# First phase of a deformable convolution on one core: zero columns written as 96 rows and one apart, square root behind the loop, loads of x ahead of table writes, last block's transposes first

## The edit

The border columns of each table, 97 rows of 2 KB each, are written as 96 rows and then one row cut into 16 pieces of 128 bytes; so each table has five zero writes in place of three. In image 0, SyncE loads the x of block i + 2 ahead of block i's table write, except in the last two blocks; the row buffer is given back (`free_rows`) ahead of the wait for the differences, in all images. The square root, and the chain of small VectorE operations around it, move from behind block 1 to behind block 9. The last block of image 0 transposes all its rows ahead of its convolutions. TensorE's first block waits for `sel` alone and only where it is used, no longer for all small loads at the start.

```diff
+            def free_rows(n, i):
                 a = i + n * BPI
-                t = table_v[n]
-                sp.wait_ge(differed, a * DIFFS + DIFFS)
-                sp.sem_inc(let_go, 1)
                 if not first_of_all(n, i):
                     sp.wait_ge(table_written, a * 16)
                 if isinstance(i, int) and i == 1:
                     sp.wait_ge(edge_written, 16 * (n + 1))
                 sp.sem_inc(rows_free, 1)
+            def write_table(n, i, par):
+                a = i + n * BPI
+                t = table_v[n]
+                sp.wait_ge(differed, a * DIFFS + DIFFS)
+                sp.sem_inc(let_go, 1)
...
             def pass_block(n, m, i, par, load):
-                if m is not None:
-                    store(m, i, 0)
+                if n is not None:
+                    free_rows(n, i)
+                if m is None:
+                    at_end = isinstance(i, int) and i >= BPI - 2
+                    if at_end:
+                        write_table(n, i, par)
+                    x_free(n, i)
+                    load()
+                    if not at_end:
+                        write_table(n, i, par)
+                    return
+                store(m, i, 0)
...
                 for col in (0, TW - 1):
-                    sp.dma_start(t[col, :, :, :].rearrange("y d c -> y (d c)"), zeros[0:TH, :]).then_inc(padded, 16)
+                    sp.dma_start(t[col, 0:H, :, :].rearrange("y d c -> y (d c)"), zeros[0:H, :]).then_inc(padded, 16)
+                    sp.dma_start(t[col, H, :, :].rearrange("d (a c) -> (d a) c", a=8),
+                                 zeros[0:16, 0:C // 8]).then_inc(padded, 16)
...
# ScalarE
+            with act.Fori(1, BPI // 2 - 1) as pair:
+                early(pair)
             act.wait_ge(setup_step, 1)
             nc.scalar.activation(bn_t[:, 1, :], bn_t[:, 0, :], ACT.Sqrt).then_inc(bn_root, 1)
-            with act.Fori(1, BPI // 2) as pair:
-                early(pair)
+            early_one(BPI - 2, 0)
+            early_one(BPI - 1, 1, VISITS)
...
# VectorE
-            dve.wait_ge(loaded_small, 16 * 8)
+            dve.wait_ge(loaded_small, 16 * 7)
...
             early(0)
+            with dve.Fori(1, BPI // 2 - 1) as pair:
+                early(pair)
...
             take_block(0, 0)
-            with dve.Fori(1, BPI // 2) as pair:
-                early(pair)
+            early_one(BPI - 2, 0)
+            early_one(BPI - 1, 1, VISITS)
...
# TensorE
-            pe.wait_ge(loaded_small, 16 * 8)
-            def early(a, par):
+            def early(a, par, first_turns=3):
                 await_rows(a, par)
-                turn_rows(a, par, range(3), xt_early)
+                turn_rows(a, par, range(first_turns), xt_early)
                 convolve(a, par, 0, zo_early)
                 convolve(a, par, 1, zo_early)
+                pe.wait_ge(loaded_sel, 16)
                 sum_taps(a, 0, zo_early[0])
-                turn_rows(a, par, range(3, VISITS), xt_early)
+                if first_turns < VISITS:
+                    turn_rows(a, par, range(first_turns, VISITS), xt_early)
                 sum_taps(a, 1, zo_early[1])
...
-            early(BPI - 1, 1)
+            early(BPI - 1, 1, VISITS)
```

More of the change, by code:

```diff
@@ L136, in build @@
         loaded_small = sem("loaded_small")
+        loaded_sel = sem("loaded_sel")
         loaded_w = sem("loaded_w")
@@ L208, in first_of_all @@
                 return isinstance(i, int) and n == 0 and i == 0
+            def free_rows(n, i):
+                a = i + n * BPI
+                if not first_of_all(n, i):
+                    sp.wait_ge(table_written, a * 16)
+                if isinstance(i, int) and i == 1:
+                    sp.wait_ge(edge_written, 16 * (n + 1))
+                sp.sem_inc(rows_free, 1)
             def write_table(n, i, par):
@@ L215, in write_table @@
                 sp.sem_inc(let_go, 1)
[L216 to L220, removed]
                 sp.dma_start(t[1:1 + W, ds(i * ROWS + 1, ROWS), :, :],
@@ L255, in pass_block @@
                     load()
-                if m is not None:
-                    store(m, i, 1)
+                store(m, i, 1)
             def pass_image(n, m):
@@ L285, in _ @@
             load_middle(0, 1, 1)
-            sp.dma_start(sel[:, :], sel_in).then_inc(loaded_small, 16)
+            sp.dma_start(sel[:, :], sel_in).then_inc(loaded_sel, 16)
             sp.dma_start(boff[:, :], b_off.rearrange("(a n) -> a n", a=1).broadcast_to([P, NOFF])).then_inc(loaded_small, 16)
@@ L307, in _ @@
             sp.wait_ge(edge_written, 16 * N)
-            sp.wait_ge(padded, 16 * 3 * N)
+            sp.wait_ge(padded, 16 * 5 * N)
         @block.gpsimd
@@ L317, in _ @@
                 nc.gpsimd.memset(v[:, :, :], 0.0).then_inc(filled, 1)
-            pool.wait_ge(padded, 16 * 3 * N)
+            pool.wait_ge(padded, 16 * 5 * N)
             pool.wait_ge(w_turned, W_BANKS)
@@ L431, in _, with early_one @@
             act.sem_inc(carried, 1)
+            def early_one(a, par, first_turns=3):
+                for v in range(first_turns):
+                    copy_rows(a, par, v, xt_early)
+                for part in range(2):
+                    shift_partials(a, part, zo_early[part])
+                for v in range(first_turns, VISITS):
+                    copy_rows(a, par, v, xt_early)
+                carry_rows(a, par)
+                sigmoid(a)
             def early(pair):
                 for par in range(2):
[L436 to L444, removed]
+                    early_one(pair * 2 + par, par)
             act.wait_ge(x_loaded[0], 32)
@@ L574, in _, with early_one @@
                 vt[0][:, 0, 0:HALVES * TAPS * NOFF].rearrange("p (g x n) -> p g x n", x=3, n=NOFF)).then_inc(woff_copied, 1)
-            dve.wait_ge(loaded_small, 16 * 8)
+            dve.wait_ge(loaded_small, 16 * 7)
+            def early_one(a, par, first_turns=3):
+                for u in range(first_turns - 1):
+                    difference(a, par, u)
+                take_offsets(a, 0, zo_early[0])
+                for u in range(first_turns - 1, DIFFS):
+                    difference(a, par, u)
+                take_offsets(a, 1, zo_early[1])
+                for k in range(MATH):
+                    coordinate(a, k)
             def early(pair):
                 for par in range(2):
[L580 to L588, removed]
+                    early_one(pair * 2 + par, par)
             nc.vector.tensor_tensor(grid[:, :, :], grid[:, :, :],
```

## The program it belongs to

```python
# N, CIN, COUT, H, W = 4, 256, 256, 96, 96; K = 9
om = conv3x3(x, w_off) + b_off
off_x, off_y, mask = om[:, 0:K], om[:, K:2*K], sigmoid(om[:, 2*K:3*K])
sy = off_y + ky + gy
sx = off_x + kx + gx
val = bilinear_sample(x, sy, sx) * mask          # four corners, zero outside the image
out = einsum('nckhw,ock->nohw', val, w)
inv = gamma * rsqrt(var + EPS)
out = relu(out * inv + (beta - mean * inv))
```

## The kernel as it stood

| what | value |
|---|---|
| time, median of 3 runs | 4285.62 us (4284.46 to 4291.15) |
| profiled execution, its own time | 4286.55 us |
| its span | 4284.7 us |
| PE busy | 3655.1 us (85%) |
| DVE busy | 3135.2 us (73%) |
| ACT busy | 2252.8 us (53%) |
| POOL busy | 2903.3 us (68%) |
| q0 (gathers), share of 16 DMA engines | 82.9% |
| q1 (all that SyncE issues) | 10.1% |
| first gather begins | 257.99 us |

### Its profile

How to read it: one execution, slowest core, us unless ns; L and a number is a source line. 1 busy time by engine, 2 the same in 40 slices (tenths; PEclk the granted TensorE clock), 3 DMA queues, 4 the chain that set the end, 5 groups by cost and what they waited for, 6 DMA issues and landing times.

```text
span 4284.7 us, 61670 instructions
## 1 busy us (share of the span) xinstructions
PE 3655.1 (85%) x14742; PEld 2245.0 (52%) x14742; DVE 3135.2 (73%) x6059; ACT 2252.8 (53%) x4295; POOL 2903.3 (68%) x2600
## 2 busy tenths in 40 slices
PE   4878889888888888888988888888888888888888
PEld 2545555555555555555555555555555555555555
DVE  1357777777777777777867777777777888888887
ACT  2445555555555555555555555555555555555555
POOL 0046767767676777777777777677667777777775
PEclk7889999999999999999999999999999999999999
DMA  3579999999999999999999999999999999999998
GB/s 106 154 260 381 354 352 366 354 383 369 346 358 368 379 362 343 378 365 363 359 348 381 367 345 370 357 372 359 341 376 359 382 407 394 387 394 406 378 410 346
DMA packets 456950, 1518.75 MB, mean 354 GB/s; under 512 B 49057, under 2 KB 74657, under 8 KB 456361
## 3 DMA queue, kind: packets, MB, share of 16 engines
q0 software_dynamic: 373248, 1359.12, 82.9%
q1 hardware_dynamic: 83396, 156.98, 10.1%
HBM read 1399.51 MB, written 115.62 MB: 354 GB/s over the span
## 4 chain that ended last, share of the span: by engine, by line
issue 27%; DMA 25%; PE 20%; POOL 11%; DVE 10%; ACT 3%; SPq 2%; POOLq 1%; DVEq 0%; ACTq 0%
DMA corners<-corner_table,idx_cur 25%; POOL corners L334 11%; PE acc L688 11%; DVE val L546 5%; PE zo L644 5%; DVE corners L537 4%; PE vt L677 2%; PE xt L658 1%; ACT val L381 1%; PE acc L644 1%; DVE trow L485 1%; SPq L299 1%; POOLq L332 1%; SPq L297 1%; ACT zc L356 0%
## 5 line engine op out<-in xcount | busy, mean ns | idle before, releaser
L334 POOL DMA_INDIRECT corners<-corner_table,idx_cur x2592 | 2901.4, 1119 | 1359.1 <-issue 981.1
L537 DVE SCALAR_TENSOR_TENSOR corners<-corners,wts_cur 128x512 f32<-128x512 f32 x2592 | 1943.0, 750 | 727.1 <-DMA corners<-corner_table,idx_cur 531.2
L688 PE MATMUL acc<-val_c,w_cko 128*128 128x384 f32 x6912 | 2465.2, 503 | 0.0
L381 ACT ACTIVATE val<-corners,wts_cur 128x256 f32<-128x256 f32 x2592 | 1245.1, 506 | 1055.4 <-DVE corners L537 1005.9
L688 PEld LDWEIGHTS acc<-val_c,w_cko 128*128 128x128 f32 x6912 | 1304.2, 198 | 762.5 <-issue 95.3
L546 DVE SCALAR_TENSOR_TENSOR val<-corners,wts_cur,val 128x256 f32<-128x256 f32 x2592 | 1241.6, 479 | 225.3 <-ACT val L381 220.2
L677 PE MATMUL vt<-ident,val 128*128 128x128 f32 x5184 | 893.8, 286 | 543.7 <-DVE val L546 541.6
L677 PEld LDWEIGHTS vt<-ident,val 128*128 128x128 f32 x5184 | 602.0, 143 | 935.7 <-DVE val L546 733.1
L388 ACT COPY val_c<-vt 128x768 f32<-128x768 f32 x864 | 687.3, 795 | 319.9 <-PE vt L677 318.1
L644 PE MATMUL zo<-xbuf,woff_c 128*96 128x384 f32 x1008 | 378.0, 503 | 0.0
L350 ACT COPY trow<-xt 96x512 f32<-96x512 f32 (+1 forms) x210 | 113.4, 540 | 361.1 <-PE xt L658 360.9
(11 more groups left out here) (55 smaller groups left out, 432.1 us busy)
## 6 DMA issues: line engine op xcount, KB each, us to landing
corner_table<-trow SPq DMA_DIRECT2D x48, 1536.0 KB, 17.2
corners<-corner_table,idx_cur POOLq DMA_INDIRECT x2592, 8.2
out<-out_sb SPq DMA_DIRECT2D x96, 384.0 KB, 7.6
xbuf<-in_x SPq DMA_DIRECT2D x80, 384.0 KB, 18.2
xbuf<-in_x SPq DMA_DIRECT2D x4, 864.0 KB, 13.2
xbuf<-in_x SPq DMA_DIRECT2D x4, 672.0 KB, 20.7
corners<-in_L_conv_w SPq DMA_DIRECT2D x2, 1152.0 KB, 8.0
corner_table<-zeros SPq DMA_DIRECT2D x8, 194.0 KB
```

The costliest lines, as they stand in the source:

```text
L334: nc.gpsimd.indirect_dma_start(out=corners[:, slot, j, :], out_offset=None, in_=tables[m], in_offset=bass.IndirectOffsetOnAxis(ap=idx_cur[ ...
L381: nc.scalar.activation(val[s % 2][:, j, :], corners[:, slot, j, 0:C], ACT.Copy, scale=wts_cur[par][:, col:col + 1]).then_inc(product, 1)
L537: nc.vector.scalar_tensor_tensor(rows[:, :, 0, :], rows[:, :, 1, :], wts_cur[par][:, col:col + 1], rows[:, :, 0, :], ALU.mult, ALU.add).th ...
L688: mm = nc.tensor.matmul(acc[oh][:, 0:GPIX], w_cko[:, half * TAPS + tap, oh * P:(oh + 1) * P], val_c[s % 2][:, half, :], start=(tap == 0 an ...
```

## Forecast, written ahead of the run

The first 65 us were taken as bound by SyncE's queue, with DMA kept busy behind the first gather. 46 + 2.5 + 5.5 = 54 us off 4285.6 gave 4231.6 us, predicted as 4232, range 4223 to 4243 us.

## On the chip

Faster: a run takes 1.7% less time than it did.

The changed kernel takes 4210.68 us (median of 4 runs, 4204.38 to 4215.90) against 4287.28 us for the kernel before (4284.46 to 4291.15): 76.6 us less, a ratio of 0.9831 with a 95% interval of 0.9807 to 0.9854. The profiled execution took 4208.07 us, with a span of 4206.3 us.

The account below looks back on a forecast made before the run.

Parts of the forecast that it names:

- the sign: Whole kernel: faster by over 0.2%, chance 0.94; within 0.2%, 0.04; slower by over 0.2%, 0.02.
- the largest term: First 65 us: splitting the zero columns frees SyncE's queue at about 19 us; ScalarE's 36.85 and 9.26 us waits vanish, 46 us.
- TensorE's earlier start: Kernel start: TensorE idles 5.47 us until the last small load; it can start some 4 us earlier, 2.5 counted for low clock.
- The end of the phase: Before the first gather: block 11's table write can issue at about 242.5 us instead of 248.3, saving 5.5 us.
- the square root costs ScalarE the same in its new place: 0: First phase: moving the square root on ScalarE changes nothing in its cost, 0 us.
- Loads ahead of table writes only shift slack: 0: Image 0's blocks: issuing loads ahead of table writes only shifts slack inside blocks of 15 us, 0 us.
- the gain passes whole to the end: Behind the first gather at 257.99 us: gathers keep DMA busy with the same work, so its gain reaches the end nearly whole.
- The strongest way to the other side: First phase: jam remains, late table writes delay loads 1-2 us per block, eating 8 us; near 4296 us; slower chance 0.02.

## Looking back

### Why the forecast had the sign and the largest term right and fell short by a third

**The main cause of the gain, forecast rightly.** In the kernel before, eight zero columns of 97 rows and 194 KB were written at 26 GB/s and held SyncE's queue from 9 to 65 us, with the row buffer of block 1 and the load of block 2's x behind them. The forecast took both of ScalarE's waits, 36.85 and 9.26 us, as gone: 46 us. With the columns alone split into 96 rows and one, on the kernel before, the first gather came 47.9 us earlier; with 97 rows put back into the changed kernel it came 48.1 us later. The 2 us on top are TensorE's clock in block 1: twelve matmuls that took 6.27 us after 38.5 us of idle time take 4.03 us. The Trainium skill's page "DMA: Bandwidth & Descriptors", section "Why a DMA increments its semaphore by 16 and not by 1", says that a DMA runs on the largest number of engines up to 16 that divides the slowest dimension, which makes one engine for 97 rows and 16 for 96. The trace agrees: a 97-row column moved at 26 GB/s with a mean busy share of 0.07 over the 16 engines, about one of them, and a mix of weights and 96-row columns moved at 339 to 442 GB/s.

**TensorE's earlier start, right in kind.** TensorE no longer waits for the last small load before its first block; the forecast saw 4 us in that and counted 2.5, for a low clock. Block 1's first row copy comes at 27.67 us with the columns split and nothing else changed, and at 23.64 us in the whole change: 4.0 us. The low clock cost less than allowed: block 0's first twelve matmuls took 4.99 us instead of 4.51.

**The end of the phase, right in kind.** The last block turns all its rows first, so that its table write has only the one before it to wait for. That was put at 5.5 us (the forecast's own two times, 248.3 and 242.5 us, give 5.8). Block 11's write now goes when block 10's has landed, 8.25 us behind it instead of 14.67. With the last block's transposes put back in their old order the first gather came 4.3 us later. Another 1.1 us of the 6.2 us that the traces show between block 11's first copy and the first gather is the clock: the first twelve matmuls of that block took 5.09 us before and take 4.03 us now, and in the old order too (4.03). The last 0.8 us were not traced.

**The step that failed: "the square root costs ScalarE the same in its new place: 0".** The forecast priced the instruction in its two places and put the difference at nothing. It did not ask what the place does to the loop behind it. With the square root in front of the loop, ScalarE loaded a table twice in each pair of blocks, 1.28 us each, at the loop's head and again ahead of the first sigmoid; with the root behind the loop it loads none there. Both loads lay on the path: TensorE waited for the row copy behind them, 2.7 and 1.6 us per pair before, 1.4 and 1.1 after, which is 1.75 us a pair. Behind the longer waits TensorE was granted its lower level for part of its next matmuls; the twelve first matmuls of blocks 2 to 9 took 44.1 us together with the root in front and 35.7 us with it behind, 8.4 us. The granted clock of the stretch was 0.88 with the root in front and 0.95 with it behind. With the square root and the VectorE chain around it put back in front, the first gather came 14.3 us later and the time was 4227.69 us against 4210.68; with a Copy in the same place, which needs no table of its own, the gather came 20.2 us earlier than that and the time was 4205.82 us. This is the main cause of what the forecast missed: 14.3 us, of the 22.6 us by which the gain of 76.6 us exceeds the forecast 54. The rows were in the trace of the kernel before, between 100 and 250 us; the forecast read there only that blocks took 15 us.

**The instruction itself costs about the same in both places, as forecast, and a little more in the new one.** In front of the loop, the root and its two loads made 3.0 us (20.0 us from block 1's first row copy to block 2's, 17.0 without them). In the new place, between block 9's sigmoid and block 10's first row copy pass 3.5 us (148.23 to 151.73), where other blocks have 0.5: again 3.0 us, 1.83 us of it ScalarE's wait for VectorE, which first finishes block 9's coordinates. Block 10 is then 2.2 us longer than with the root in front (14.92 us to block 11's first row copy, not 12.75): a table load of 1.28 us stands ahead of its sigmoid, and its first twelve matmuls take 5.34 us behind a wait of 4.43 us, not 4.03. With the Copy in front the first gather was 5.9 us earlier than in the changed kernel; that is the most that a better place for the root could give by these runs, since no kernel here that keeps the root reached it.

**"Loads ahead of table writes only shift slack: 0"** holds: when the loads went behind the writes again the first gather came 1.6 us later, and 1.1 us of that arose in block 0, before the order of loads and writes could act.

**The sum, measured by the first gather:** 47.9 (split) + 14.3 (square root) + 4.3 (last block's order) + 4.0 (early start) + 1.6 (order of loads) = 72.1 us, of 73.9 us. The split was added alone and the early start read against it; the others were undone alone, so 1.8 us may lie between them. Two of the terms also hold scatter of the first block: 0.7 of the 14.3 us and 1.1 of the 1.6 us arose before block 1's first row copy, where neither edit acts. Without these the parts make 70.3 us and 3.6 us stay open, among them 1.1 us of clock in block 11. That the gain passes whole to the end was right: behind the first gather the kernel takes 4022 us after and 4027 us before, and the other kernels measured took 4024 to 4038 us there. The other 2.7 us to the medians' 76.6 us are within the scatter of that stage.

**The strongest way to the other side** had columns of 96 rows staying on one engine and late table writes holding back the loads. Neither came: the columns are issued in 0.4 to 1.2 us each, and from block 2's first row copy to block 10's it takes 11.2 us less than before, not more.

### What to carry to other kernels

A function that needs another activation table costs more than its own load: placed in front of a loop, it can put loads into every iteration. So look for the table loads inside the loop on both sides of such a move, and see which engine waits behind them and at what clock it comes back. A DMA over an odd number of rows such as 97 is worth a look whenever its issue holds a queue for microseconds; splitting off the odd row was two thirds of this gain. And where the scatter of a long later stage hides a term, measure it by the start of that stage.

### What the runs showed of the hardware

- A table load took 1.28 us and the function ran 0.02 us behind it (94.28 and 95.58 us, the square root of the kernel before). The Trainium skill's page "ScalarE: Activation LUTs", section "What ACT_TABLE_LOAD costs", gives 1283 ns and a drain of about 1380 ns on top. The first agrees; no such drain shows in these rows, and the measurement decides.
- Which function stands ahead of the loop decides whether table loads stand in it: with a square root there the first phase had 10 loads, eight of them in the loop over blocks 2 to 9, with a Copy in the same place it had one, and none in the loop. That a load at the head brings a table without the sigmoid, so that the sigmoid needs another, is read from where the loads stand, not shown by itself.
- Waits of 1 to 3 us go with a fall of TensorE's clock to its lower level (1.2 of 2.4 GHz) for some of the next matmuls, but the length of one wait does not settle it. With the Copy in front, twelve matmuls behind waits of 1.11 us took 4.03, 5.50, 5.30 and 4.03 us in four blocks, and behind waits of 1.4 us they took 4.03 us three times. Only the sum over many blocks tells the kernels apart.
